# Two attention stages with all engine orders laid out anew, routing once for two units, no overwritten products and a bf16 mask product

## The edit

The loop over bodies is gone: all units are written out on each engine, and each engine's steps stand in a new order, with a lag in rounds for each step (`n - 3` is a step of the unit begun three rounds ago). The orders of TensorE and of ScalarE are shown in short form below the diff. The two products into `pt_ps` and `s_ps` whose results are overwritten (`warm`) are gone. The mask product takes bf16 operands, made once in `behind_the_first_layer`. The routing (expert, rank, destination) is done for two units, four tiles, at once; `oh` in f32 is gone and `oh16` serves both uses; the rows to be scattered have four buffers, not two. All loads of x are issued at the start, each unit with its own semaphore.

```diff
-        def bodies(eng, body):
-            for n in range(-3, 3):
-                body(n, n % 2, [n + k >= 0 for k in range(-1, 4)])
-            with eng.Fori(0, (UNITS - 6) // 2) as i:
-                for k in range(2):
-                    body(2 * i + k + 3, (k + 1) % 2, [True] * 5)
...
+        row, = each("row", [P, CT, ROW], F32, ROWS_HELD)
+        eq, ei, rk, rsel = each("eq ei rk rsel", [P, TILES_AT_ONCE, EXPERTS])
+        oh16, = each("oh16", [P, TILES_AT_ONCE, EXPERTS], BF16)
...
-                    warm(pt_ps, FILL)
-                    pe.wait_ge(s_pr, b + 1)
...
-                    warm(s_ps, FILL)
-                    nc.tensor.matmul(s_ps, C["ident"], mask[:, :, :], start=True, stop=False, skip_group_check=True)
...
+                if 0 <= n - 1 < UNITS:
+                    u = n - 1
+                    if u > 0:
+                        pe.wait_ge(s_sd, u)
+                    nc.tensor.matmul(s_ps, ident16[:, :], mask16[:, :, :], start=True, stop=False, skip_group_check=True).then_inc(s_mk, 1)
...
+                if 0 <= n - 5 < UNITS and (n - 5) % 2:
+                    u = n - 5
+                    pe.wait_ge(s_oh, u // 2 + 1)
+                    nc.tensor.matmul(rank_ps[:, 0:8 * TILES_AT_ONCE], strict16[:, :], oh16[u // 2 % 2][:, :, :], start=True, stop=False, skip_group_check=True)
+                    for t in range(TILES_AT_ONCE):
+                        for later in range(t + 1, TILES_AT_ONCE + 1):
+                            last = nc.tensor.matmul(rank_ps[:, 8 * later:8 * later + 8], ones16[:, :], oh16[u // 2 % 2][:, t, :], start=False,
+                                                    stop=(t + 1 == TILES_AT_ONCE), skip_group_check=True)
+                    last.then_inc(s_rank, 1)
...
+                if 0 <= n - 8 < UNITS:
+                    u = n - 8
+                    pool.wait_ge(s_dest, u // 2 + 1)
+                    pool.wait_ge(s_xc, u + 1)
...
-                    V.tensor_tensor(oh[dj][:, :, :], index, spread(em[dj]), ALU.is_equal)
-                    V.tensor_tensor(oh16[dj][:, :, :], index, spread(em[dj]), ALU.is_equal).then_inc(s_oh, 1)
...
+                if 0 <= n - 6 < UNITS and (n - 6) % 2:
+                    u = n - 6
+                    dve.wait_ge(s_lg, u + 1)
+                    V.tensor_reduce(lmx[u // 2 % 2][:, :], lg, AX.X, ALU.max).then_inc(s_lmx, 1)
...
+            nc.vector.tensor_copy(F["ident16"][:, :], C["ident"])
+            nc.vector.tensor_copy(F["mask16"][:, :, :], C["pairmask"].unsqueeze(1).to_broadcast([P, 8, 32]))
```

More of the change, by code:

```diff
@@ L472, in ffn_attention @@
     TILES = UNITS * CT
-    DVE_S, DVE_B, DVE_C, DVE_D = 2, 3, 4, 8
-    FILL = 1
+    AT_ONCE = 2
+    TILES_AT_ONCE = AT_ONCE * CT
+    ROWS_HELD = 4
     SCALE = 32.0 ** -0.5
@@ L478, in ffn_attention @@
         sem = PhaseSemaphores(nc, ctx, tag)
-        each = lambda name, shape, dt=F32: [sb(f"{name}{j}", shape, dt) for j in range(2)]
+        each = lambda names, shape, dt=F32, count=2: ([sb(f"{name}{j}", shape, dt) for j in range(count)]
+                                                      for name in names.split())
         x = sb("x", [P, TILES, D])
@@ L482, in ffn_attention @@
             "WqT", "WkT", "WvT", "WoT", "WgT", "bq", "bk", "bv", "bo", "g1", "be1"))
[L483 to L488, removed]
-        qx, ptx = F["q_spread"], F["probs_spread"]
[L490 to L498, removed]
+        strict16, ones16, pads = F["strict16"], F["ones16"], F["pads"]
+        ident16, mask16 = F["ident16"], F["mask16"]
+        sst, st = each("sst st", [P, CT, 6])
+        smv, mv = each("smv mv", [P, CT, 2])
+        sve, srs, ve, rst = each("sve srs ve rst", [P, CT])
+        h, hb, v, oT, r, rg = each("h hb v oT r rg", [P, CT, P])
+        hT, kT, yT = each("hT kT yT", [P, 256])
+        mx, su, rs = each("mx su rs", [P, 8])
+        sd, ex, pr = each("sd ex pr", [P, 8, 32])
+        qx, ptx = F["q_spread"], F["probs_spread"]
+        row, = each("row", [P, CT, ROW], F32, ROWS_HELD)
+        lmx, em = each("lmx em", [P, TILES_AT_ONCE])
+        eq, ei, rk, rsel = each("eq ei rk rsel", [P, TILES_AT_ONCE, EXPERTS])
+        oh16, = each("oh16", [P, TILES_AT_ONCE, EXPERTS], BF16)
+        dest, = each("dest", [P, TILES_AT_ONCE], I32)
+        base, = each("base", [P, EXPERTS])
         ps = ctx.enter_context(nc.psum_tensor(tag + "ps", [P, 8, 512], F32))
@@ L509, in ffn_attention @@
[L509 to L514, removed]
@@ L529, in pT_quarter @@
-        def pT_quarter(j, k):
-            rows = slice(32 * k, 32 * k + 32)
-            return ptx[j][rows, :, k, :], tiles(pt_ps[rows, :])
+        yT_ps, lg_ps, rank_ps = ps[:, 6, 0:256], ps[:, 7, 0:8 * TILES_AT_ONCE], ps[:, 7, 256:256 + 8 * TILES_AT_ONCE + 8]
+        tiles = lambda a: a.rearrange("p (c e) -> p c e", c=CT)
+        scores = s_ps.rearrange("p (g k) -> p g k", k=32)
+        lg = lg_ps.rearrange("p (t e) -> p t e", e=EXPERTS)
+        spread = lambda a: a[:, :].unsqueeze(2).to_broadcast([P, TILES_AT_ONCE, EXPERTS])
@@ new lines, in ffn_attention @@
+        index = C["expert_less_8"].unsqueeze(1).to_broadcast([P, TILES_AT_ONCE, EXPERTS])
+        s_ends, s_pads = sem("expert_ends_ready"), sem("pads_stored")
+        s_sx, s_srs, s_h, s_hb, s_hTt, s_hT, s_q, s_kv, s_qx, s_kT = (sem(k) for k in (
+            "x_stats", "x_rstd", "normed", "h_plus_bo", "hT_psum", "hT_copied", "q_product", "kv_product", "q_spread", "k_copied"))
+        s_vv, s_mk, s_sc, s_mx, s_sd, s_ex, s_su, s_rs, s_pr, s_pTt = (sem(k) for k in (
+            "v_copied", "mask_product", "scores", "scores_max", "scores_less_max", "scores_exp", "exp_sums", "exp_sums_inverse", "probs", "probsT_psum"))
@@ new lines, in ffn_attention @@
+        s_px, s_pv, s_oT, s_mha, s_r, s_st, s_rst, s_rg, s_tok, s_y = (sem(k) for k in (
+            "probsT_spread", "pv_product", "oT_copied", "mha_product", "r_ready", "r_stats", "r_rstd", "r_scaled", "token_in_row", "y_ready"))
+        s_xc, s_yTt, s_yT, s_lg, s_lmx, s_eq, s_ei, s_em, s_oh, s_rank = (sem(k) for k in (
+            "x_in_row", "yT_psum", "yT_copied", "logits", "logits_max", "logits_at_max", "experts_at_max", "expert_chosen", "one_hot", "ranks"))
+        s_rk, s_bs, s_rsel, s_dest, s_xst, s_sve, s_rst_sums, s_ve = (sem(k) for k in (
+            "ranks_in_region", "base_moved", "rank_chosen", "dest_ready", "x_sums", "x_variance", "r_sums", "r_variance"))
@@ L534, in store_pads @@
+        s_x = [sem(f"x_loaded{u}") for u in range(UNITS)]
+        s_scat = [sem(f"scattered{k}") for k in range(ROWS_HELD)]
         def store_pads(eng, experts):
@@ L545, in _ @@
             by_tile = x_dram.rearrange("s (g l) d -> g l s d", l=8)
-            def load(n, j):
+            for u in range(UNITS):
                 for t in range(CT):
[L549 to L562, removed]
+                    sp.dma_start(x[:, u * CT + t:u * CT + t + 1, :], by_tile[u * CT + t:u * CT + t + 1]).then_inc(s_x[u], 16)
             store_pads(sp, range(0, EXPERTS // 2))
@@ L567, in _ @@
         def _(pe):
[L568 to L578, removed]
-                    for t in range(CT):
[L580 to L583, removed]
-                    for t in range(CT):
[L585 to L591, removed]
+            for n in range(UNITS + 5):
+                if 0 <= n - 5 < UNITS:
+                    u = n - 5
+                    pe.wait_ge(s_y, u + 1)
+                    for t in range(CT):
+                        last = nc.tensor.transpose(yT_ps[:, P * t:P * t + P], row[u % 4][:, t, 0:D], C["ident"])
+                    last.then_inc(s_yTt, 1)
+                if 0 <= n - 3 < UNITS:
+                    u = n - 3
+                    pe.wait_ge(s_pr, u + 1)
+                    for t in range(CT):
+                        last = nc.tensor.transpose(pt_ps[:, P * t:P * t + P], pr[u % 2][:, 4 * t:4 * t + 4, :], C["ident"])
+                    last.then_inc(s_pTt, 1)
+                if 0 <= n - 2 < UNITS:
+                    u = n - 2
+                    pe.wait_ge(s_kT, u + 1)
+                    pe.wait_ge(s_mk, u + 1)
+                    for pair in range(8):
+                        last = nc.tensor.matmul(s_ps[:, 32 * pair:32 * pair + 32], qx[u % 2][:, 2 * pair:2 * pair + 2, :, :],
+                                                kT[u % 2][:, 32 * pair:32 * pair + 32], start=False, stop=(pair == 7), skip_group_check=True)
+                    last.then_inc(s_sc, 1)
+                if 0 <= n - 5 < UNITS:
+                    u = n - 5
+                    pe.wait_ge(s_yT, u + 1)
+                    if u >= 2:
+                        pe.wait_ge(s_bs, (u - 2) // 2 + 1)
@@ L592, in body @@
                     for t in range(CT):
-                        last = nc.tensor.matmul(lg_ps[:, 8 * t:8 * t + 8], yT[dj][:, P * t:P * t + P], wg,
-                                                start=True, stop=True)
+                        at = 8 * (u % 2 * CT + t)
```

(218 more changed lines are left out.)

201 lines of the change are left out of this document (22 added, 179 removed).

## The computation

```python
def _mha(x, Wqkv, bqkv, Wo, bo):          # S = 16 sequences attend to one another
    qkv = x @ Wqkv.T + bqkv               # at each of 256 positions, 4 heads of 32
    q, k, v = jnp.split(qkv, 3, axis=-1)
    ...
    scores = jnp.einsum('bhqd,bhkd->bhqk', q, k) * (1.0 / np.sqrt(hd))
    att = jax.nn.softmax(scores, axis=-1)
    o = jnp.einsum('bhqk,bhkd->bhqd', att, v)
    ...
    return o @ Wo.T + bo
def _moe(x, Wg, W1, b1, W2, b2):
    idx = jnp.argmax(xf @ Wg.T, axis=-1)  # one of 8 experts for each row
    ...
y = _layer_norm(x + _mha(x, Wqkv, bqkv, Wo, bo), g1, be1)
z = _layer_norm(y + _moe(y, Wg, W1, b1, W2, b2), g2, be2)
```

## Where the time went without the edit

| what | value |
|---|---|
| median of 3 runs | 880.57 us (879.0 to 881.59) |
| the profiled execution: time, span | 882.16 us, 880.3 us |
| TensorE matmul busy, of the span | 688.6 us (78%) |
| VectorE busy | 600.9 us (68%) |
| ScalarE busy | 543.1 us (62%) |
| GpSimd busy | 475.7 us (54%) |
| TensorE busy, clock in 220 to 240 us | 19.41 of 20 us, 1.00 |
| TensorE busy, clock in 300 to 320 us | 5.63 of 20 us, 0.50 |
| first and last copy of hT, both stages | 174.3 us and 738.5 us |

### One profiled run, no edit

How to read it: one execution, slowest core, us unless ns; L and a number is a source line. 1 busy time by engine, 2 the same in 40 slices (tenths; PEclk the granted TensorE clock), 3 DMA queues, 4 the chain that set the end, 5 groups by cost and what they waited for, 6 DMA issues and landing times. The chain is left out here.

```text
span 880.3 us, 18422 instructions
## 1 busy us (share of the span) xinstructions
PE 688.6 (78%) x5216; PEld 596.5 (68%) x5216; DVE 600.9 (68%) x2203; ACT 543.1 (62%) x1431; POOL 475.7 (54%) x700
## 2 busy tenths in 40 slices
PE   3999998399999618996058888887599999249991
PEld 2788887277787508996047777776477877249990
DVE  2999896258888633776178998893278887525773
ACT  2877874167777416662268888885477776146760
POOL 4466655216666510777456777654146666304775
PEclk9999998599999858998588999999699999569995
DMA  8700000121011146651300000000121111346621
GB/s 281 244 13 20 19 17 16 41 62 41 33 36 36 37 99 177 190 168 34 111 1 1 19 13 13 12 19 19 55 60 37 36 36 37 81 125 183 195 79 34
DMA packets 53134, 60.07 MB, mean 68 GB/s; under 512 B 5984, under 2 KB 43616, under 8 KB 52800
## 3 DMA queue, kind: packets, MB, share of 16 engines
q1 hardware_dynamic: 46192, 43.89, 17.3%
q0 software_dynamic: 5568, 13.54, 4.6%
q10 hardware_dynamic: 1296, 1.71, 0.8%
HBM read 39.28 MB, written 20.89 MB: 68 GB/s over the span
## 5 line engine op out<-in xcount | busy, mean ns | idle before, releaser
L1064 ACT ACTIVATE experts_hh<-experts_ps,experts_wst 128x128 f32<-128x128 f32 x312 | 83.2, 410 | 45.8 <-PE experts_ps L1007 43.5
L1007 PE MATMUL experts_ps<-experts_yT,experts_wst 128*128 128x128 f32 x624 | 78.9, 288 | 4.0 <-ACT experts_yT L1070 4.0
L1007 PEld LDWEIGHTS experts_ps<-experts_yT,experts_wst 128*128 128x128 f32 x624 | 76.8, 204 | 5.0 <-ACT experts_yT L1070 5.0
L728 POOL DMA_INDIRECT scratch_rows<-att_row,att_dest x64 | 65.8, 1029 | 25.0 <-issue 14.6
L1033 PE MATMUL experts_ps<-ffn_w,experts_hh 128*128 x624 | 73.2, 276 | 0.0
L676 ACT ACTIVATE ffn_q_spread<-att_ps,ffn_weights 32x256 f32<-32x256 f32 x128 | 59.6, 465 | 19.6 <-PE att_ps L598 18.2
L1033 PEld LDWEIGHTS experts_ps<-ffn_w,experts_hh 128*128 128x128 f32 x624 | 71.3, 192 | 0.3 <-issue 0.3
L635 PEld LDWEIGHTS att_ps<-att_kT,ffn_q_spread 128*128 128x128 f32 x512 | 60.5, 193 | 12.1 <-issue 9.9
L635 PE MATMUL att_ps<-att_kT,ffn_q_spread 128*128 128x32 f32 x512 | 62.2, 276 | 2.0 <-ACT att_v L682 1.7
L718 POOL TENSOR_SCALAR att_ve<-att_mv 128x2 f32<-128x2 f32 x32 | 10.1, 316 | 81.5 <-DVE att_mv L798 81.5
L686 ACT ACTIVATE ffn_probs_spread<-att_ps 32x256 f32<-32x256 f32 x128 | 47.4, 370 | 6.1 <-PE att_ps L611 4.9
(11 more groups left out here) (266 smaller groups left out, 2294.6 us busy)
## 6 DMA issues: line engine op xcount, KB each, us to landing
experts_wst<-in_w1b_dram SPq DMA_DIRECT2D x34, 322.0 KB, 3.3
experts_row<-scratch_rows SPq DMA_DIRECT2D x78, 128.5 KB, 2.4
att_x<-x SPq DMA_DIRECT2D x64, 64.0 KB
ffn_w1b<-in_w1b_dram SPq DMA_DIRECT2D x1, 2576.0 KB, 15.1
gla_x<-in_x_dram SPq DMA_DIRECT2D x16, 128.0 KB, 4.2
ffn_w<-in_w_dram SPq DMA_DIRECT2D x1, 2048.0 KB, 9.0
x<-gla_x SPq DMA_DIRECT2D x16, 128.0 KB
rk_x<-x_rows SPq DMA_DIRECT2D x16, 128.0 KB, 2.6
```

The lines of the kernel that those rows point to most:

```text
L728: G_.indirect_dma_start(F["scratch_rows"], bass.IndirectOffsetOnAxis(ap=dest[dj][:, t:t + 1], axis=0), row[dj][:, t, :], None).then_inc(s_ ...
L1007: last = nc.tensor.matmul(hh_ps[j][:, P * f:P * f + P], wst[n % STAGES][j][:, P * f:P * f + P], yT[:, j, :], start=True, stop=True)
L1064: last = nc.scalar.activation(hh[k][:, j, f, :], hh_ps[j][:, P * f:P * f + P], ACT.Relu, bias=w[j][:, DF + f:DF + f + 1])
```

## A guess before measuring

The prediction took TensorE's work to bound the attention loop at 7.58 us a unit; 6.3 us a unit saves 19 us a stage, less 2 for filling and draining, so 880.6 - 2 x 17 = 846 us, range 830 to 868.

## Measured

The kernel now needs 4.5% less time.

| what | before | after |
|---|---|---|
| median of 4 runs each | 879.79 us (878.07 to 881.59) | 839.28 us (837.33 to 845.97) |
| ratio after to before, 95% interval | | 0.955 (0.950 to 0.961) |
| profiled execution: time, span | 882.16, 880.3 us | 838.24, 836.4 us |
| VectorE, ScalarE busy, of the span | 68%, 62% | 69%, 65% |

A forecast was written before the change was run, and what follows sets the result against it.

The forecast's parts named there:

- TensorE sets this pace: In the attention loop before, TensorE, busy for 19.48 of 20 us at full clock, sets the 7.58 us a unit.
- The sum: Both attention stages: 880.6 - 2 x 17 = 846 us, from 19 us a stage less perhaps 2 us for filling and draining.
- the new order refills the waits: Attention loop: the new order mostly refills idle time behind the waits; no engine needs over 6.1 us, a unit taken as 6.3.
- The work left to TensorE: Attention loop: without the overwritten products (1.0 to 1.2 us) and some 0.4 us of mask product, about 5.9 to 6.1 us a unit.
- 19 were forecast: Each attention stage: about 15 intervals run at the new pace, 1.3 us less a unit, so 19 us a stage.
- filling and draining: Ends of each attention stage: routing waits for a second unit, scatter lies about two rounds further behind; cost perhaps 2 us.
- The routing once for two units: VectorE in the attention loop: routing for two units with one operation left out saves 0.8 to 0.9 us, leaving some 5.5.
- The way to the other side: Attention loop: new gaps lower TensorE's clock, its 6 us pass 7.6, time near 890 us; slower by over 0.3%: chance 0.08.
- The 0.83 that the prediction took from the RWKV stage: Another stage of the kernel: TensorE busy for 15.95 of 20 us was granted 0.83 of the clock; supports the slower case.

## Afterwards

### Why the prediction was right, and for partly the wrong reason

The predicted 846 us, 34 us less, stands beside 839.28 us measured, 40 us less. The main cause of the gain is the new order of the engines: with the new order and all of the old TensorE work put back the kernel took 853.8 us (ratio 0.971, 0.968 to 0.975) and a unit 6.8 us instead of 7.6. Dropping the overwritten products and the f32 mask gave the other 14.5 us. It could do so only in the new order, where TensorE waited for no other engine any more (66.00 of 66 us busy with the products put back); in the old order the same removal cost 41 us.

"TensorE sets this pace", said of the kernel before, is the step that failed. It was read from 19.48 busy us of 20, but part of that busy time was the overwritten products themselves, run while TensorE would have waited. With them gone and the mask in bf16, in the old order, the kernel took 921.6 us, and a round at full clock still 7.56 us, with TensorE waiting 0.53 us for the probs and 0.83 us for the copy of v. Letting GpSimd compute the rstd of x first, which takes out the wait of VectorE before h, gave 881.4 us alone; with h also put ahead of the row step, which takes out its other wait for GpSimd, 881.3 us. Only with half of the spread of q left out as well did the time fall, to 872.1 us at 7.39 us a unit. The old pace reads as an interlock, several loops of waits through the four engines of nearly equal length; which loop held it was not isolated.

Part of the hit is luck. The sum counts the work taken off TensorE as the gain, and in the old order that step alone loses 41 us. What carried the forecast is half a sentence, that the new order refills the waits, which enters the sum only as the 0.2 us between 6.1 and 6.3 us a unit. It was the right guess, and the 27 us of the new order hang on it: VectorE's waits for GpSimd before h and the row, 8.0 us in 80 before, appear no more in the list of its waits.

The sum, term by term. The work left to TensorE was put at 5.9 to 6.1 us a unit (the rows, 19.48 of 20 us at 7.58 us less 1.4 to 1.6, give 5.8 to 6.0) and the pace at 6.3. Measured at full clock, with no wait of a matmul listed, the pace is 5.8 to 6.1 us. The 15 intervals of the first stage took 113.4 us and take 89.9 (172.75 to 262.60 us): the first five, while the pipeline fills, 37.1 and now 25.6 us, the other ten 76.3 and now 64.2, 6.4 us each, since they hold the rounds in which the clock fell. So the loop gave 23.6 us in the first stage and 22.7 in the second where 19 were forecast, nearly half of it in the first five intervals, though filling was forecast as a cost.

The stretch behind the loop, from the last copy of hT to the experts' first load, did grow: 36.5 us before and 40.9 now in the first stage, 4.4 more, and 3.2 more in the second, where 2 us were forecast for filling and draining together. That the routing waits for a second unit is not the reason: with the routing for each unit this stretch is 40.9 us too (263.37 to 304.28 us). What lengthens it was not isolated. The net is 19.1 and 19.6 us a stage, forecast 17.

The routing once for two units, taken as 0.8 to 0.9 us of VectorE a unit, is worth 0.3 us of its busy time and none of the kernel's: 839.7 us with the routing done for each unit.

The way to the other side, a clock that falls without the overwritten products, was real. It did not reach 890 us because in the new order the clock fell only in short stretches of the loop (0.68 in 210 to 215 us), with rounds of 8.1 and 7.4 us among those of 6, some 4 us of the first stage by the copies of hT; the mean of 200 to 280 us is 0.92. In the old order the same removal took it to 0.77 over 200 to 280 us. Why the new order holds the clock better was not isolated. The Trainium skill, "TensorE: Matmul & The Clock Gate", section "Part 1: The HAM clock gate", says that how busy TensorE has lately been sets its clock; the removal in the old order agrees in the direction (77.83 busy us of 80 at 1.00 before, 71.48 at 0.77 without the products), but the busy time that the profile prints is no measure of it, as the last section shows.

### What to carry to other kernels

A busy share near 100% does not name the engine that sets the pace if part of that work is filling: ask first whether the engine would wait without it, and look at who waits for whom in one round. When engines run fixed orders of nearly equal length, relieving one wait alone can only make the next one longer, as it did here twice; the order as a whole moved the time. And products that seem useless can hold the clock: here, with the f32 mask, they saved 41 us in the old order and cost 14.5 us in the new one, so try them anew with each order.

### What the hardware showed unexpectedly

The clock sits on an edge in the old order. Only the mask product changed from two f32 passes to one in bf16, with both overwritten products kept, took the clock in 220 to 300 us from between 0.98 and 1.00 to between 0.83 and 0.92 and the kernel from 881 to 899 us. TensorE was then still busy for 18.6 to 19.2 of 20 us, while with half of the spread of q left out besides, 32.77 busy us of 36, that is 18.2 of 20, had 1.00 (692 to 728 us). The kernel after shows the same without any wait of a matmul in the list:

```profile
195.00:200.00 5.00, 5.00 (x49) 4.15 (x48) 4.32 (x17) 4.83 (x13) 2.02 (x4) 1.00 0.01 3
200.00:205.00 5.00, 5.00 (x46) 4.54 (x46) 4.83 (x24) 4.27 (x11) 2.74 (x5) 0.79 0.00 0
```

TensorE is busy for all of both stretches, and for all of 240 to 260 us at 1.00 as well. The busy share of the profile, in which the ends of matmuls are modelled, does not foretell the clock; what would was not found here.

The 0.83 that the prediction took from the RWKV stage of the kernel before (460 to 480 us, 15.95 busy us of 20) is another case. It is the mean over a stretch behind one long wait, with 0.50 in 460 to 465 us and 1.00 from 470 us on:

```profile
462.50 0.69 PE L1274 MATMUL rk_ps<-consts,rk_h 128*128 128x128 f32 x2 [5.59 <-ACT rk_h L1379]
```

In 500 to 520 us the same stage had 15.94 busy us with waits of 2.46 and 1.56 us, and kept 1.00. So that 0.83 was no price for 80% busy.
